# GpSimd writes part of the sources' ones, TensorE takes more of the additions, and the convolution's start is reordered

**Profile.** One profiled execution on the slowest core, in us unless ns is written; L12 is line 12 of the kernel. 1 busy time (PEld: TensorE's weight loads), 2 busy tenths in 40 slices (PEclk: granted clock), 3 DMA queues, 4 the chain that ended last, 5 costly groups with the idle time before them and its releaser, 6 DMA issues. The chain is left out here.

```text
span 2077.5 us, 27007 instructions
## 1 busy us (share of the span) xinstructions
PE 1907.7 (92%) x8787; PEld 1028.8 (50%) x8811; DVE 945.2 (45%) x2884; ACT 494.9 (24%) x1360; POOL 317.3 (15%) x342
## 2 busy tenths in 40 slices
PE   8998997999989799979997698878889999989999
PEld 4454455777644334433443333334334444458877
DVE  7464455000179987997898510166320111041002
ACT  0152351111134351243225121155110000010000
POOL 0000000333327304710760000000000000010001
PEclk9999998999999899989998899989899999989999
DMA  4003009998277406710766399771440220079984
GB/s 162 1 1 102 1 19 353 400 352 323 65 240 234 121 1 218 210 46 16 205 188 244 122 335 387 275 237 54 157 173 0 86 86 0 0 269 403 345 300 162
DMA packets 180632, 357.99 MB, mean 172 GB/s; under 512 B 28784, under 2 KB 38272, under 8 KB 180492
## 3 DMA queue, kind: packets, MB, share of 16 engines
q1 hardware_dynamic: 157516, 285.94, 38.1%
q0 software_dynamic: 22976, 70.23, 11.3%
HBM read 334.43 MB, written 21.69 MB: 171 GB/s over the span
## 5 line engine op out<-in xcount | busy, mean ns | idle before, releaser
L1099 PEld LDWEIGHTS ps<-tokT,w 128*128 128x128 f32 x2304 | 259.8, 192 | 10.7 <-issue 6.7
L1099 PE MATMUL ps<-tokT,w 128*128 128x128 f32 x2304 | 260.6, 275 | 3.1 <-DVE tokT L1244 3.1
L1557 POOL DMA_INDIRECT w<-xl_d,src_i x216 | 211.7, 980 | 297.1 <-DMA xl_d<-XL 229.0
L1651 PE MATMUL ps<-XP,wide 128*128 (+1 forms) x456 | 200.3, 520 | 0.0
L1322 POOL DMA_INDIRECT spread_d<-N,slot x12 | 11.8, 981 | 698.2 <-DVE slot L1203 695.1
L1651 PEld LDWEIGHTS ps<-XP,wide 128*128 128x128 f32 x456 | 77.1, 189 | 80.5 <-issue 79.5
L1753 ACT ACTIVATE wide<-oht 128x128 fp32r<-128x128 bf16 x228 | 67.9, 307 | 198.8 <-PE ps L1656 187.6
L1656 PE MATMUL ps<-w,ident 128*128 128x512 f32 x216 | 111.9, 600 | 2.4 <-DMA w<-xl_d,src_i 2.0
L1118 PE MATMUL ps<-w,O 128*128 128x512 f32 x256 | 111.2, 592 | 0.0
L1258 DVE TENSOR_TENSOR hT<-act,ps 128x512 f32<-128x512 f32 x20 | 13.8, 688 | 177.2 <-ACT act L1151 177.2
L1159 ACT ACTIVATE O<-ps,b 128x128 f32<-128x128 f32 x128 | 36.6, 369 | 188.2 <-PE ps L1099 188.2
(11 more groups left out here) (501 smaller groups left out, 3009.7 us busy)
## 6 DMA issues: line engine op xcount, KB each, us to landing
w<-L_ffn_W SPq DMA_DIRECT2D x16, 2048.0 KB, 12.8
w<-L_ffn_W SPq DMA_DIRECT2D x8, 4096.0 KB, 17.2
w<-fc1T SPq DMA_DIRECT2D x32, 1024.0 KB, 14.3
w<-fc2T SPq DMA_DIRECT2D x32, 1024.0 KB, 14.3
w<-L_ffn_w_gate SPq DMA_DIRECT2D x20, 1024.0 KB, 9.5
w<-L_ffn_w_up SPq DMA_DIRECT2D x20, 1024.0 KB, 12.0
w<-L_ffn_w_down SPq DMA_DIRECT2D x10, 2048.0 KB, 15.1
w<-L_ffn_w SPq DMA_DIRECT2D x8, 2048.0 KB, 13.8
```

The costliest lines, as they stand in the source:

```text
L1099: m = pe.matmul(k.ps[:, 1 + (q * ins + i) % 4, s * P:(s + 1) * P], self.W1[u][i][:, f, (q * T + s) * P:(q * T + s + 1) * P], self.tokT[:, ...
L1557: gp.indirect_dma_start(self.G[:, u, :], None, k.xl_d, bass.IndirectOffsetOnAxis(ap=k.src_i[:, i:i + 1].bitcast(U32), axis=0)).then_inc(k. ...
L1651: m = pe.matmul(bank, self.wide[:, i % DEEP, :], self.XP[:, q].rearrange("p t n -> p (t n)")[:, bass.ds(at, D)], start=False, stop=(q == 1 ...
```

**Timings so far.**

| what | value |
|---|---|
| time, median of 3 runs | 2079.32 us (2076.79 to 2084.87) |
| the profiled execution's own time, and its span | 2079.19 us, 2077.5 us |
| TensorE, VectorE, ScalarE, GpSimd busy | 92%, 45%, 24%, 15% |
| from 820 to 860 us (an edge stage) TensorE, VectorE, GpSimd busy | 40.0, 40.0, 30.6 of 40 us |
| an indirect DMA on GpSimd in that stage, start to start | 1.25 us |
| last gather's end / last dot's end, layer 1 | 701.3 / 706.4 us |
| the same, layer 2 | 890.6 / 900.3 us |
| the same, layer 3 | 1081.6 / 1092.6 us |
| adjacency stage, layer 2 (912 to 949.3 us): granted clock of its first 6 us, and of the rest | 0.56, 1.00 |
| in that stage, start to start: a tile's two writes on VectorE | 0.27 + 0.22 us |
| 924 to 930 us: products of TensorE, writes of VectorE (two of each make a tile) | 30, 26 |
| GpSimd's iota of 128x512 at the program's start | 0.54 us |
| the convolution's block: its first DMA issue, its first transpose, its first product of x and W | 1357.9, 1364.4, 1370.0 us |

**Computes.**

```python
for k in range(3):                                   # third block, ea2: 8704 edges and 512 loops more
    xl = x @ Wl[k] + bl[k]
    xr = x @ Wr[k] + br[k]
    ef = ea2 @ We[k]
    m = jax.nn.leaky_relu(xl[src2] + xr[dst2] + ef, SLOPE)
    logit = m @ att[k]
    alpha = _segment_softmax(logit, dst2, n)
    out = jax.ops.segment_sum(xl[src2] * alpha[:, None], dst2, num_segments=n) + b_out[k]
    h = out + x
    x = jax.nn.relu(normalised(h) * gamma[k] + beta[k])
...
y = jnp.einsum('meth,edh->metd', h, fc2_w) + fc2_b   # fourth block, its last products
out = jax.nn.gelu(y.reshape(b * s, d) @ next_w.T + next_b, approximate=False)
...
support = x @ weight                                 # fifth block
msgs = support[src] * edge_vals[:, None]
out = jax.ops.segment_sum(msgs, dst, num_segments=x.shape[0]) + bias
```

**Modification.** In the edge stage TensorE's short products are issued for four tiles together instead of two, and VectorE adds the source's rows of tiles 1, 4 and 7 of every eight (28 of 76) instead of every odd one (38). In the adjacency stage GpSimd writes the sources' ones of tiles 5, 11, 17 and so on (12 of 76 in each layer). The last piece of the fourth block's fc2 weights is loaded in two halves, each waited for by itself. ScalarE ends that block with a root. In the convolution VectorE normalises before it splits the weights, makes one tile and not four before it copies the transposes, and TensorE loads its position words one at the start and the others between its products.

```diff
@@ -1557,6 +1557,15 @@
                 gp.indirect_dma_start(self.G[:, u, :], None, k.xl_d,
                                       bass.IndirectOffsetOnAxis(ap=k.src_i[:, i:i + 1].bitcast(U32), axis=0)
                                       ).then_inc(k.pool_slot[u].sem, 16)
+            if l == self.LAYERS - 1:
+                gp.wait_ge(self.looked_up.sem, self.looked_up.at(2 * (l + 1)))
+            else:
+                gp.wait_ge(self.low_turned.sem, self.low_turned.at(l + 1))
+            for i in range(EA):
+                if self.by_pool(i):
+                    if i >= DEEP:
+                        gp.wait_ge(self.added.sem, self.added.at(EA * l + i - DEEP + 1))
+                    self.choose(gp, l, i).then_inc(self.chosen_p.sem, 1)
 
     def landed(self, eng, l, i):
@@ -1629,11 +1638,11 @@
         pe.wait_ge(self.rows_ready.sem, self.rows_ready.at(T * (l + 1)))
         if l == 0:
             pe.wait_ge(self.we_loaded.sem, self.we_loaded.at(16 * 28))
-        for two in range(0, EA, 2):
-            for i in (two, two + 1):
+        for quad in range(0, EA, QUAD):
+            for i in range(quad, quad + QUAD):
                 if i >= DEEP:
-                    if self.by_vector(i):
-                        pe.wait_ge(self.summed.sem, self.summed.at(EA // 2 * l + (i - DEEP) // 2 + 1))
+                    if self.by_vector(i - DEEP):
+                        pe.wait_ge(self.summed.sem, self.summed.at(self.sums(l, i - DEEP)))
                     else:
                         pe.wait_ge(self.dotted.sem, self.dotted.at(EA * l + i - DEEP + 1))
@@ -1658,7 +1667,11 @@
 
     def by_vector(self, i):
 
-        return i % 2 == 1
+        return i % 8 in (1, 4, 7)
+
+    def sums(self, l, i):
+
+        return sum(self.by_vector(j) for j in range(EA)) * l + sum(self.by_vector(j) for j in range(i + 1))
 
     def maxima(self, pe, l):
@@ -1683,6 +1696,8 @@
             at, u = self.at(words, i, N), i % DEEP
             pe.wait_ge(self.high.sem, self.high.at(EA * l + i + 1))
             pe.wait_ge(self.chosen.sem, self.chosen.at(EA * l + i + 1))
+            if self.by_pool(i):
+                pe.wait_ge(self.chosen_p.sem, self.chosen_p.at(EA // 6 * l + i // 6 + 1))
             for half in (self.dh[l], self.dl[l]):
                 m = pe.matmul(k.ps[:, T:2 * T, :].rearrange("p b n -> p (b n)")[:, bass.ds(at, N)], half[u],
@@ -1892,7 +1907,7 @@
 
         def dot(i):
             if self.by_vector(i):
-                v.wait_ge(self.summed.sem, self.summed.at(EA // 2 * l + i // 2 + 1))
+                v.wait_ge(self.summed.sem, self.summed.at(self.sums(l, i)))
                 rows = self.r[i % QUAD]
             else:
@@ -1943,8 +1958,12 @@
         for i in range(EA - LAG + 1, EA):
             lowest(i)
 
+    def by_pool(self, i):
+
+        return i % 6 == 5
+
     def choose(self, v, l, i):
-        v.tensor_scalar(self.os[l][i % DEEP], self.k.ramp[:], self.k.src_f[:, i:i + 1], None, ALU.is_equal)
+        return v.tensor_scalar(self.os[l][i % DEEP], self.k.ramp[:], self.k.src_f[:, i:i + 1], None, ALU.is_equal)
 
     def edge_weights(self, v, l):
@@ -1974,7 +1993,7 @@
         for i in range(EA):
             if i >= DEEP:
                 v.wait_ge(self.added.sem, self.added.at(EA * l + i - DEEP + 1))
-            if i >= EARLY:
+            if i >= EARLY and not self.by_pool(i):
                 self.choose(v, l, i)
             v.tensor_scalar(self.dl[l][i % DEEP], k.ramp[:, 0:P], k.dst_f[:, i:i + 1], self.me[:, i:i + 1],
@@ -2098,6 +2117,13 @@
                 o = slice(q * 512, (q + 1) * 512)
                 sp.dma_start(self.W1[u][:, :, o], rows_of(k.i["fc1T"][2 * j + u])[:, :, o]
                              ).then_inc(k.pos_first[u][q].sem, 16)
+
+    def load_last(self, sp):
+        k, j, q, half = self.k, EXPERTS // 2 - 1, T - 1, T // 2
+        for first, signal in ((q * T, [x[q] for x in k.pos_second]), (q * T + half, k.pos_last)):
+            o = slice(first, first + half)
+            for u in range(2):
+                sp.dma_start(self.W2[u][:, o, :], rows_of(k.i["fc2T"][2 * j + u])[:, o, :]).then_inc(signal[u].sem, 16)
 
     def load_second(self, sp, j, q=None, experts=(0, 1)):
@@ -2164,7 +2190,10 @@
                         sp.dma_start(nb, bcast(i_["L1_ffn_next_b"])).then_inc(k.loaded.sem, 16)
                     for q in range(T):
                         sp.wait_ge(summed.sem, summed.at(T * (j - 1) + q + 1))
-                        x.load_second(sp, j, q)
+                        if j == PAIRS - 1 and q == T - 1:
+                            x.load_last(sp)
+                        else:
+                            x.load_second(sp, j, q)
 
             @block.tensor
@@ -2247,6 +2276,9 @@
                             pe.wait_ge(gelued.sem, gelued.at(T * j + s // T + 1))
                             for u in range(2):
                                 pe.wait_ge(k.pos_second[u][s // T].sem, k.pos_second[u][s // T].at(16 * (j + 1)))
+                        if j == PAIRS - 1 and s == HT - T // 2:
+                            for u in range(2):
+                                pe.wait_ge(k.pos_last[u].sem, k.pos_last[u].at(16))
                         for u in range(2):
                             m = pe.matmul(k.ps[u * SL:(u + 1) * SL, 6, :], hT[:, s, u * SL:(u + 1) * SL],
@@ -2289,6 +2321,7 @@
                     m.then_inc(gelued.sem, 1)
                 for n in range(T):
                     last(n)
+                a.activation(rstd[:, 0, 0:1], k.eps[:, 0:1], ACT.Sqrt)
 
             @block.vector
@@ -2405,15 +2438,15 @@
             @block.vector
             def _(v):
                 ch = Chain(v, k.dve_step)
-                ch.link(split3(v, ch, [w[:] for w in wp], k.ew[:], rest[:]))
-                for q in range(3):
-                    last = v.tensor_copy(wf[q][:], wp[q][:])
-                last.then_inc(k.weights_split.sem, 1)
                 v.wait_ge(k.conv_root.sem, k.conv_root.at(1))
                 ch.link(v.reciprocal(rstd[:], rstd[:]))
                 for t in range(T):
                     v.tensor_scalar(k.N[:, t, :], k.X[:, t, :], k.row_mv[:, t, 0:1], rstd[:, t:t + 1],
                                     ALU.subtract, ALU.mult).then_inc(k.conv_normed.sem, 1)
+                ch.link(split3(v, ch, [w[:] for w in wp], k.ew[:], rest[:]))
+                for q in range(3):
+                    last = v.tensor_copy(wf[q][:], wp[q][:])
+                last.then_inc(k.weights_split.sem, 1)
                 v.wait_ge(k.weights_split.sem, k.weights_split.at(1))
 
@@ -2428,12 +2461,11 @@
                         m = v.tensor_scalar(dw[u][q][:], k.ramp[:, 0:P], k.dst_f[:, edge], wf[q][:, col],
                                             ALU.is_equal, ALU.mult)
                     m.then_inc(k.conv_ready.sem, 1)
-                for i in range(4):
-                    place(i)
+                place(0)
                 for f in (1, 3):
                     v.wait_ge(k.conv_turned.sem, k.conv_turned.at(f + 1))
                     v.tensor_copy(k.NT[:, f, :], k.ps[:, f, :]).then_inc(k.conv_cols_v.sem, 1)
-                for i in range(4, EB):
+                for i in range(1, EB):
                     place(i)
                 v.wait_ge(k.loaded.sem, k.loaded.at(32))
@@ -2477,14 +2509,20 @@
 
             @block.tensor
             def _(pe):
-                words = [pe.value_load(k.words[0:1, w:w + 1], min_val=0, max_val=P * T ** WORD - 1)
-                         for w in range(EW)]
+                words = []
+
+                def load_words(last):
+                    while len(words) < min(last, EW):
+                        w = len(words)
+                        words.append(pe.value_load(k.words[0:1, w:w + 1], min_val=0, max_val=P * T ** WORD - 1))
+                load_words(1)
                 for t in range(T):
                     pe.wait_ge(k.conv_normed.sem, k.conv_normed.at(t + 1))
                     for f in range(T):
                         m = pe.transpose(k.ps[:, f, t * P:(t + 1) * P], k.N[:, t, f * P:(f + 1) * P], k.ident[:])
                         if t == T - 1:
                             m.then_inc(k.conv_turned.sem, 1)
+                load_words(2)
                 pe.wait_ge(k.loaded.sem, k.loaded.at(32))
                 pe.wait_ge(k.conv_cols_v.sem, k.conv_cols_v.at(2))
@@ -2505,6 +2543,7 @@
                         m = pe.matmul(k.ps[:, T + t, :], k.NT[:, f, t * P:(t + 1) * P], W[:, f, :],
                                       start=(f == 0), stop=(f == T - 1))
                     m.then_inc(k.conv_out.sem, 1)
+                    load_words(2 * t + 4)
                     for i in range(4 * t, 4 * t + 4):
                         add(i)
```

(9 more changed lines are left out.)

**Effect.** The edit hardly moved the run time (+0.24%).

The changed kernel is a little slower: 2085.8 us median (2079.05 to 2096.46) against 2081.2 us (2076.79 to 2085.87), 42 runs of each, ratio 1.0024 with a 95% interval of 1.0016 to 1.0033. The profiled execution took 2088.07 us, its span is 2086.3 us, against 2079.19 and 2077.5 before.

A forecast was written before the change was run, and what follows sets the result against it. TensorE and VectorE were taken as busy at once, with VectorE bounding the edge stage and GpSimd's gathers capping its gain. Edge 10, adjacency -3 and seam 5 made 12 us: 2067 us, range 2055 to 2081 us.

The forecast's parts named there:

- 10 us of gain in the edge stages: Edge stage, three layers: ten additions fewer on VectorE, gain capped by gathers, give 0.4, 4.3 and 5.5 us.
- a gain of 5 at the seam: Fourth block's end and convolution's start: wait of 1.6 us for last weights goes, earlier transposes give 3.4 us net.
- I count a net loss of 1 us per layer, 3 in all: Adjacency stages: GpSimd may hold VectorE up while it writes, against a gain of at most 1 us per layer.
- The rival named in the prediction, 36 stops of 1 us: Adjacency stages: GpSimd's 36 writes each stop VectorE about 1 us, adding 26 us; kernel 2090 us; chance one in ten.
- The relief of VectorE: Adjacency stage: VectorE loses twelve ones, 3.2 us per layer, but TensorE is nearly as late, so at most 1 us comes.

**Why the prediction was wrong.**

The prediction was 2067 us, 12 us less than before, with a chance of 0.58 for faster by over 0.5%. Measured was a ratio of 1.0024, 5 us slower, an outcome in the band within 0.5% that had got 0.31. The forecast added 10 us of gain in the edge stages, a loss of 3 in the adjacency stages and a gain of 5 at the seam (the end of the fourth block and the start of the convolution). The three parts alone measured a gain of 3, a loss of 13 and a gain of 3. Point by point:

- **Main cause.** GpSimd's 36 writes of the sources' ones (128x512 each, twelve in each of the three adjacency stages) make the kernel 13 us slower: with these writes alone the ratio was 1.0061 (1.0042 to 1.0080), and with all of the change but them it was 0.9962 (0.9949 to 0.9975). They slow VectorE itself. When GpSimd repeated twelve of VectorE's writes per layer into a buffer that nobody read, the kernel took 20 us more than without them. In the timeline a write of GpSimd (1.65 us) costs VectorE mostly 0.55 to 0.7 us, in two pieces of about 0.3 to 0.45 and 0.25 us, while the write that VectorE is spared is worth 0.27 us. With the median loss of 0.64 us, eleven times 0.64 - 0.27 is 4.1 us per layer (the first of a layer's twelve falls where VectorE mostly waits). Measured were 3 to 4 us more in each adjacency stage, and with these writes alone 0.5 to 0.8 us more in the stretch before it.
- **The step that failed: "I count a net loss of 1 us per layer, 3 in all".** The mechanism was named, but its size was mis-set: the only row behind it was GpSimd's iota of 0.54 us, another operation, and the write took 1.65 us. Measured is 13 us in place of 3. The rival named in the prediction, 36 stops of 1 us, was right in kind and one and a half times too large in size. A chance of one in ten for it was too low: VectorE hardly paused in this stage before the change, so a stop of it had little room to hide, and the trace of before had no such compare on GpSimd from which to size the stop. The Trainium skill, page "SBUF — State Buffer", section "SBUF: two separate sides", says that whichever of GpSimd and a VectorE operation in a two-port mode starts first has the shared ports for its whole instruction and the other is fully blocked. The trace agrees that VectorE stands still beside GpSimd's write, and not that it does so for the whole of it: of GpSimd's 1.6 us VectorE lost 0.7, in two pieces with writes at their usual pace between. Which ports or modes were at work no run here shows.
- **The edge stage was counted at 10 us and gave 3.** This is the second term that was too large. The edge stage's change alone measured 0.9985 (0.9969 to 1.0000). The prediction took VectorE as the bound and let the gathers cap the gain. They cap it harder than it said: a layer's 72 take 91 to 94 us from the first one's start to the last one's, changed or not, and with the change the last dot ends 5.3 to 6.4 us after the last gather's end. So the stages of layers 2 and 3 shrink by 3 us each and not by 4.3 and 5.5. For layer 3 the prediction went by a gather that was the last but one; the last ended at 1082.9 us, not 1081.6. Layer 1 gained nothing: its stage took 91.5 us with the whole change and 92.9 to 93.6 us in four other kernels with the same edge stage, against 91.9 before; why it was longer there stays open.
- **A wait that was not foreseen took part of that back.** TensorE loads ten registers ahead of the minima's transposes; these loads used to lie in its idle time at the end of the edge stage (9.2 us in layer 3). Now TensorE finishes with the last gathers, later against VectorE's end than before, and the transposes come up to 1.5 us after the last minimum. With the edge stage's change alone the stretch to the adjacency stage grew by 0.9 to 1.5 us per layer. That the loads fill this gap is read from the program; no kernel moved them.
- **The relief of VectorE was counted at most 1 us per layer.** With the ones of eleven tiles left out altogether, the adjacency stage was 1.6 us shorter than with all of them on VectorE. So the most that this part could win in three layers was about 5 us.
- **The seam was right.** 5 us were forecast; alone it measured 0.9984 (0.9973 to 0.9996), 3 us, and 4.9 us in the trace. The wait of 1.6 us for the last weights is gone. The transposes start 5.3 us earlier after the block's first DMA issue, and the products behind them 3.5 us earlier. A part of what is lost in between lies in a wait of 2.4 to 2.9 us, which the profile puts to the load of the bias; the prediction had named only the register loads.

**What to carry to other kernels.**

Before work goes to an idle engine, ask whether it can write while the busy one writes; a relief of 0.27 us that stops the busy engine for 0.6 to 0.7 us is a loss, and an engine without gaps shows such a stop in full. A cheap way to measure it is to let the helper repeat the busy engine's work into a buffer that nobody reads: nothing can wait for it, so what the kernel loses is what the helper disturbs. And where a stage is fed by gathers, first compare the time that all of them take (91 to 94 us here) with the stage (92 us before). Then take the least distance from last gather to last result from the layer that already waits for them: it caps what faster arithmetic can give in the others.

**What the runs showed of the hardware.**

- A compare of 128x512 in 16 bits took 1.65 us on GpSimd and 0.34 us on VectorE (0.27 from start to start). The Trainium skill, page "GPSIMD Engine Reference", section "4.1 Engine selection", puts one-input elementwise operations on GpSimd at roughly line rate; here one compare took it about six times what VectorE needs from start to start.
- VectorE was not stopped for all of GpSimd's write but in two pieces, mostly of 0.3 to 0.46 us and about 0.25 us. In the case shown, four writes of VectorE started while GpSimd's one was listed as running.
- VectorE's listed durations changed without its pace: with all ones on VectorE beside the new edge stage they were 0.387 and 0.350 us on average against 0.344 and 0.305 before, but in 6 us it still started 26 or 27 writes. Starts, not lengths, tell whether VectorE slowed.
- Four products with 15 rows each, issued together from partitions 0, 32, 64 and 96, are shown within 0.40 us, as two of them had been within 0.39 us; in both cases the next product starts 0.32 us after the first of them, so four cost what two had.
- An indirect DMA of GpSimd that gathers 128 rows started 1.25 us after the one before it for most of a layer, and a layer's 72 took 91 to 94 us, with the edge stage's change and without it.
